# The scan of a recurrent state: four fused VectorE instructions per step for each of two halves, and read-out products by VectorE

## The chip, the cores and the metric

The kernel runs on one core of a Trainium2 chip. The metric is the device time in microseconds of one execution. Five engines of the core work side by side, each through its own list of instructions: TensorE (PE, its weight loads PEld), VectorE (DVE), ScalarE (ACT), GpSimd (POOL) and SyncE (SP), which here only issues transfers (DMAs). They wait for each other by semaphores. An instruction of VectorE that needs what an earlier one of VectorE wrote waits by a semaphore too.

## The reference

A decoder of four layers on 2 x 1024 tokens of 256 channels, twelve sublayers in all. The change is in the first, an attention of the RWKV kind. After projections of the tokens it runs this recurrence over the 1024 tokens, for 2 sequences x 16 heads, each with a state of 16 x 16:

```
def step(wkv, x):
    d, a, knt, rk, vt, rt = x
    tmp = jnp.einsum('bhj,bhjk->bhk', a * knt, wkv)
    wkv = d[..., None] * wkv - knt[..., None] * tmp[:, :, None, :] + vt[..., None] * rk[:, :, None, :]
    return (wkv, jnp.einsum('bhij,bhj->bhi', wkv, rt))
```

For each column k of the state: the old column is weighted by a·kn and summed over j to tmp; the new column is the old one times the decay, less kn times tmp, plus v times rk. The output of the token is the new state times r, summed over k. All in float32.

## The kernel before

The sublayers follow each other; each is a block of work with a barrier of all engines behind it. `rwkv` computes decay, a·kn (`akn`), kn, v, rk and r, stores them to DRAM as rows over time, calls `state_scan`, and loads what that stored as `out`.

`state_scan` lays the state over the partitions: 32 pairs of sequence and head (BH) times 4 groups (KG) of 4 columns k each (KD = 4). A partition thus holds 4 x 16 = 64 values of the state, which is one VectorE instruction of 128 x 64. Time is cut into 16 chunks (NSC) of 64 steps (SC). Two buffers (index u) alternate.

- SyncE loads a chunk with 24 DMAs: four tensors by j into `jin` (decay, akn, kn, v; L3442) and two by k into `kin` (rk, r; L3444), both with time innermost. In `jin[:, u, a, :, t]` the 16 values of a step are therefore 64 words apart. Chunk n's load waits until chunk n − 2 is scanned, read out and stored.
- GpSimd makes all v·rk of a chunk ahead (`make_add`, L3471, four instructions of 128 x 1024 into `add`) and, once a chunk is scanned, the products of all its states with r (`make_read`, L3480, four instructions into `read`).
- VectorE runs the recurrence, six instructions a step: the products of the state before with akn (L3534) and with decay (L3535), the sum of the first over j (L3537, a reduce 64 to 4), the decayed state plus `add` (L3539), kn times the sum (L3541), and the difference, which is the new state in `hist` (L3543). Each waits with `dve.wait_ge(step, ...)` for those whose results it reads. L3543 is needed by the next step's L3534.
- TensorE sums `read` over k and over the groups with a matrix of ones (L3502, 16 matmuls a chunk), ScalarE copies the sums from PSUM (L3514), SyncE stores them (L3449).

`hist_ready`, `add_ready`, `read_ready`, `sum_ready` and `out_ready` are counted once a chunk (or half chunk); a `Signal` begins with a credit, so that the first waits pass. VectorE's program is a hardware loop (`Fori`) over pairs of chunks, its body written out: 2 x 64 steps.

Of the kernel before, what the change touches and what calls it, by code (L numbers as in the profile page):

```python
# [11 lines left out]
ALU = mybir.AluOpType  # L12
# [3 lines left out]
P = 128  # L16
# [3282 lines left out]
SC = 64  # L3299
# [93 lines left out]
def state_scan(k, rows, out_rows):  # L3393
# [5 lines left out]


    nc = k.nc
    by_j = [rows[n].rearrange("(s j) t -> s j t", j=D) for n in ("decay", "akn", "kn", "v")]
    by_k = [rows[n].rearrange("(s k) t -> s k t", k=D) for n in ("rk", "r")]
    outs = out_rows.rearrange("(s j) t -> s j t", j=D)
    with k.sublayer("L0s") as (sb, sem):
        jin = sb("jin", [P, 2, 4, D, SC])
        kin = sb("kin", [P, 2, 2, KD, SC])
        add = sb("add", [P, 2, SC, KD, D])
        hist = sb("hist", [P, 2, SC, KD, D])
        read = sb("read", [P, SC, KD, D])  # L3410
        t_a, t_b, t_c, t_d = (sb(f"t{n}", [P, KD, D]) for n in range(4))
        t_s = sb("ts", [P, KD])
        pick = sb("pick", [P, BH])
        out = sb("out", [BH, 2, D, SC])
        step = sem("step")
        landed = [Signal(sem(f"landed{u}")) for u in range(2)]
        pick_landed = sem("pick_landed")
        add_ready, hist_ready, read_ready, sum_ready, out_ready = (
            Signal(sem(n)) for n in ("add_ready", "hist_ready", "read_ready", "sum_ready", "out_ready"))
        stored = Signal(sem("stored"), credit=32)  # L3420
        LOADS = 6 * KG
        HALF = 512 // D
        NH = SC // HALF
        state0 = hist[:, 1, SC - 1]

        with nc.Block() as block:
            @block.sync
            def _(sp):
                sp.dma_start(pick[:], k.inp["c_bh"]).then_inc(pick_landed, 16)
                for s in (*landed, stored):  # L3430
                    s.start(sp)

                def load(i, u):

                    n = i * 2 + u
                    hist_ready.wait(sp, n - 1)
                    read_ready.wait(sp, n - 1)
                    add_ready.wait(sp, n - 1)
                    for g in range(KG):
                        p = slice(g * BH, (g + 1) * BH)  # L3440
                        for a, src in enumerate(by_j):
                            sp.dma_start(jin[p, u, a], src[:, :, ds(n * SC, SC)]).then_inc(landed[u].sem, 16)  # L3442
                        for a, src in enumerate(by_k):
                            sp.dma_start(kin[p, u, a], src[:, g * KD:(g + 1) * KD, ds(n * SC, SC)]).then_inc(landed[u].sem, 16)  # L3444

                def store(i, u):
                    n = i * 2 + u
                    out_ready.wait(sp, (n + 1) * NH)
                    sp.dma_start(outs[:, :, ds(n * SC, SC)], out[:, u]).then_inc(stored.sem, 16)  # L3449

                load(0, 0)
                load(0, 1)
                with sp.Fori(0, NSC // 2 - 1) as i:
                    for u in range(2):
                        store(i, u)
                        load(i + 1, u)
                for u in range(2):
                    store(NSC // 2 - 1, u)
                stored.wait(sp, 16 * NSC)

            @block.gpsimd
            def _(pool):
                add_ready.start(pool)
                read_ready.start(pool)

                def make_add(i, u):
                    n = i * 2 + u
                    landed[u].wait(pool, (i + 1) * 16 * LOADS)
                    hist_ready.wait(pool, n - 1)
                    for c in range(KD):  # L3470
                        a = pool.tensor_tensor(add[:, u, :, c, :], jin[:, u, 3].rearrange("p j t -> p t j"),  # L3471
                                               kin[:, u, 0, c, :].unsqueeze(2).broadcast_to([P, SC, D]), ALU.mult)
                    a.then_inc(add_ready.sem, 1)

                def make_read(i, u):
                    n = i * 2 + u
                    hist_ready.wait(pool, n + 1)
                    sum_ready.wait(pool, n * NH)
                    for c in range(KD):
                        a = pool.tensor_tensor(read[:, :, c, :], hist[:, u, :, c, :], kin[:, u, 1, c, :].unsqueeze(2).broadcast_to([P, SC, D]), ALU.mult)  # L3480
                    a.then_inc(read_ready.sem, 1)

                make_add(0, 0)
                with pool.Fori(0, NSC // 2 - 1) as i:
                    make_add(i, 1)
                    make_read(i, 0)
                    make_add(i + 1, 0)
                    make_read(i, 1)
                make_add(NSC // 2 - 1, 1)
                make_read(NSC // 2 - 1, 0)  # L3490
                make_read(NSC // 2 - 1, 1)

            @block.tensor
            def _(pe):
                sum_ready.start(pe)
                pe.wait_ge(pick_landed, 16)
                with pe.Fori(0, NSC) as n:
                    read_ready.wait(pe, n + 1)
                    for half in range(NH):
                        out_ready.wait(pe, n * NH + half + 1 - NH)  # L3500
                        for c in range(KD):
                            mm = pe.matmul(k.ps[half][:BH, :], pick[:], read[:, ts(half, HALF), c, :], start=c == 0, stop=c == KD - 1)  # L3502
                        mm.then_inc(sum_ready.sem, 1)

            @block.scalar
            def _(act):
                out_ready.start(act)
                with act.Fori(0, NSC // 2) as i:
                    for u in range(2):
                        n = i * 2 + u  # L3510
                        stored.wait(act, (n - 1) * 16)
                        for half in range(NH):
                            sum_ready.wait(act, n * NH + half + 1)
                            act.activation(out[:, u, :, ts(half, HALF)], k.ps[half][:BH, :].rearrange("s (t j) -> s j t", j=D), ACT.Copy).then_inc(out_ready.sem, 1)  # L3514

            @block.vector
            def _(dve):
                hist_ready.start(dve)
                dve.memset(state0, 0.0).then_inc(step, 1)
                dve.wait_ge(step, 1)  # L3520
                with dve.Fori(0, NSC // 2) as i:
                    for u in range(2):
                        n = i * 2 + u
                        dve.sem_clear(step)
                        landed[u].wait(dve, (i + 1) * 16 * LOADS)
                        add_ready.wait(dve, n + 1)
                        read_ready.wait(dve, n - 1)
                        done = 0
                        for t in range(SC):
                            prev = hist[:, u, t - 1] if t else hist[:, 1 - u, SC - 1]  # L3530
                            row = lambda a: jin[:, u, a, :, t].unsqueeze(1).broadcast_to([P, KD, D])
                            if t:
                                dve.wait_ge(step, done)
                            dve.tensor_tensor(t_a[:], prev, row(1), ALU.mult).then_inc(step, 1)  # L3534
                            dve.tensor_tensor(t_b[:], prev, row(0), ALU.mult).then_inc(step, 1)  # L3535
                            dve.wait_ge(step, done + 1)
                            dve.tensor_reduce(t_s[:], t_a[:], AX.X, ALU.add).then_inc(step, 1)  # L3537
                            dve.wait_ge(step, done + 2)
                            dve.tensor_tensor(t_c[:], t_b[:], add[:, u, t], ALU.add).then_inc(step, 1)  # L3539
                            dve.wait_ge(step, done + 3)  # L3540
                            dve.tensor_tensor(t_d[:], row(2), t_s[:].unsqueeze(2).broadcast_to([P, KD, D]), ALU.mult).then_inc(step, 1)  # L3541
                            dve.wait_ge(step, done + 5)
                            last = dve.tensor_tensor(hist[:, u, t], t_c[:], t_d[:], ALU.subtract)  # L3543
                            last.then_inc(step, 1)
                            done += 6
                        dve.wait_ge(step, done)
                        dve.sem_inc(hist_ready.sem, 1)  # L3547


def rwkv(k):  # L3550
# [165 lines left out]
```

## Time and profile before

| | |
|---|---|
| median of 3 runs | 5993.31 us (5990.27 to 5995.56) |
| the profiled execution | 5992.27 us |
| its span, first to last instruction | 5990.5 us |
| VectorE busy in the span | 3151.1 us, 53% |
| TensorE busy | 3481.3 us, 58% |
| GpSimd busy | 595.6 us, 10% |
| L3534, L3535 (1024 each) | 314.1 and 318.2 us busy |
| L3471, L3480 (64 each, GpSimd) | 158.1 and 121.9 us busy |

Busy time of an engine adds up the durations of its instructions, overlaps counted once. The durations of instructions that follow each other on VectorE overlap, so that the mean of a group is not what each adds to the time: for that the starts in the timeline are read. The engines take turns as the bound in different sublayers, so that the shares of the whole span say little about one stage.

### The profile page before, as it was taken

How to read it: one execution, taken by the hardware profiler on the slowest of the kernel's cores; microseconds unless marked ns; L12 is line 12 of the kernel's file. 1: busy time of each engine (PE TensorE's matmuls, PEld its weight loads, DVE VectorE, ACT ScalarE, POOL GpSimd, SP SyncE). 2: the span in 40 equal slices, each digit the busy share in tenths (PEclk: the TensorE clock that was granted, in tenths of full speed). 3: DMA queues.
4: the chain of work that ended last, by engine and by line, in shares of the span. 5: the costliest groups of instructions: out<-in, count | busy, mean ns of one | idle time of the engine just before them, and what ended most of it. 6: DMA issues, size and time to landing. Idle time of an engine off the chain costs nothing. (4 is left out here: it accounts for less than half of the span.)

```text
span 5990.5 us, 63850 instructions
## 1 busy us (share of the span) xinstructions
PE 3481.3 (58%) x20012; PEld 2249.4 (38%) x20012; DVE 3151.1 (53%) x10041; ACT 1158.0 (19%) x3167; POOL 595.6 (10%) x372
## 2 busy tenths in 40 slices
PE   3640101101102693998668878447789585677997
PEld 1220000000000362887268855225445363453555
DVE  1219999999996372112346557776210003664562
ACT  1100000000000270222210017442111011241551
POOL 0001122112111002001121400000000112000000
PEclk8875555555556796999766668759689797788999
DMA  1020101111110002443000000000000132000000
GB/s 60 32 75 20 34 17 34 30 21 34 25 25 16 15 2 114 175 175 144 23 8 0 7 10 4 19 0 8 6 36 0 44 130 63 1 13 2 1 1 30
DMA packets 233710, 217.79 MB, mean 36 GB/s; under 512 B 179144, under 2 KB 213529, under 8 KB 228954
## 3 DMA queue, kind: packets, MB, share of 16 engines
q1 hardware_dynamic: 219226, 114.86, 7.0%
q0 software_dynamic: 14208, 99.63, 4.7%
q8 instruction: 126, 2.06, 0.1%
q14 instruction: 150, 1.23, 0.1%
HBM read 171.45 MB, written 42.99 MB: 36 GB/s over the span
## 5 line engine op out<-in xcount | busy, mean ns | idle before, releaser
L3502 PE MATMUL psum<-L0s_read,L0s_pick 128*32 128x512 f32 x256 | 149.5, 751 | 1335.8 <-POOL L0s_read L3480 1335.8
L3502 PEld LDWEIGHTS psum<-L0s_read,L0s_pick 128*32 128x32 f32 x256 | 32.8, 134 | 1452.4 <-issue 1452.4
L3534 DVE TENSOR_TENSOR L0s_t<-L0s_hist,L0s_jin 128x64 f32<-128x64 f32 x1024 | 314.1, 307 | 91.1 <-POOL L0s_add L3471 28.0
L3535 DVE TENSOR_TENSOR L0s_t<-L0s_hist,L0s_jin 128x64 f32<-128x64 f32 x1024 | 318.2, 311 | 0.0
L3514 ACT ACTIVATE L0s_out<-psum 32x512 f32<-32x512 f32 x32 | 18.8, 587 | 1508.0 <-PE psum L3502 1508.0
L2612 PE MATMUL psum<-L0f_xc,L0f_w 128*128 128x256 f32 x1344 | 299.3, 381 | 7.8 <-DMA L0f_w<-in_L_ffn_experts,L0f_experts 7.8
L3541 DVE TENSOR_TENSOR L0s_t<-L0s_jin,L0s_ts 128x64 f32<-128x64 f32 x1024 | 298.4, 291 | 0.0
L3543 DVE TENSOR_TENSOR L0s_hist<-L0s_t 128x64 f32<-128x64 f32 x1024 | 254.2, 248 | 35.2
L3539 DVE TENSOR_TENSOR L0s_t<-L0s_t,L0s_add 128x64 f32<-128x64 f32 x1024 | 271.8, 265 | 0.0
L2612 PEld LDWEIGHTS psum<-L0f_xc,L0f_w 128*128 128x128 f32 x1344 | 254.7, 191 | 41.9 <-issue 8.2
L2654 DVE TENSOR_TENSOR L0f_inner_h<-psum,L0f_gated 128x256 f32<-128x256 f32 x168 | 71.3, 424 | 363.8 <-ACT L0f_gated L2632 363.7
L3471 POOL TENSOR_TENSOR L0s_add<-L0s_jin,L0s_kin 128x1024 f32<-128x1024 f32 x64 | 158.1, 2499 | 848.5 <-DMA L0s_kin<-L0a_rows_r 848.5
L3191 PE MATMUL psum<-L1a_pick,L1a_qk 128*128 128x8 f32 x1088 | 208.5, 337 | 47.9 <-POOL L1a_qk L3170 47.9
L3191 PEld LDWEIGHTS psum<-L1a_pick,L1a_qk 128*128 128x128 f32 x1088 | 207.2, 300 | 49.6 <-DMA L1a_spread<-in_c_spread 48.2
L2793 PE MATMUL psum<-L2r_h,L2r_w 128*128 128x512 f32 x512 | 220.8, 593 | 3.1 <-ACT L2r_h L2814 3.1
L3537 DVE TENSOR_REDUCE L0s_ts<-L0s_t 128x4 f32<-128x64 f32 x1024 | 216.7, 212 | 0.0
L3210 PE MATMUL psum<-L1a_attnT,L1a_spread 128*128 128x128 f32 (+1 forms) x1088 | 172.1, 328 | 45.1 <-DVE L1a_pv L3283 23.5
L3480 POOL TENSOR_TENSOR L0s_read<-L0s_hist,L0s_kin 128x1024 f32<-128x1024 f32 x64 | 121.9, 1934 | 761.6 <-DVEq L3547 761.6
L2821 DVE COPY L2f_logits<-psum 128x32 f32 x4 | 0.8, 192 | 354.0 <-PE psum L2801 354.0
L3170 POOL TENSOR_TENSOR L1a_qk<-L1a_qs,L1a_ks 128x2176 f32<-128x2176 f32 x32 | 143.5, 4506 | 435.4 <-SPq L3160 277.3
L3210 PEld LDWEIGHTS psum<-L1a_attnT,L1a_spread 128*128 128x128 f32 (+1 forms) x1088 | 162.2, 237 | 59.4 <-DVE L1a_pv L3283 26.6
L274 PE MATMUL psum<-ident,xr 128*128 128x128 f32 x352 | 90.9, 352 | 154.8 <-DVE xr L239 99.1
(813 smaller groups left out, 7528.8 us busy)
## 6 DMA issues: line engine op xcount, KB each, us to landing
L2f_w<-in_L_ffn_eW POOLq DMA_DIRECT2D x16, 1024.0 KB, 8.5
L0s_jin<-L0a_rows_decay SPq DMA_DIRECT2D x64, 128.0 KB, 3.0
L0s_jin<-L0a_rows_akn SPq DMA_DIRECT2D x64, 128.0 KB, 3.2
L0s_jin<-L0a_rows_kn SPq DMA_DIRECT2D x64, 128.0 KB, 3.4
L0s_jin<-L0a_rows_v SPq DMA_DIRECT2D x64, 128.0 KB, 3.3
L0f_slot_rows<-L0f_slots_zero SPq DMA_DIRECT2D x6, 1024.0 KB, 8.7
L0f_x<-L0f_slot_rows SPq DMA_DIRECT2D x24, 256.0 KB, 9.4
L0f_out_rows<-L0f_y SPq DMA_DIRECT2D x24, 256.0 KB, 9.5
```

The lines of the kernel that those rows point to most:

```text
L2612: mm = pe.matmul(k.ps[m % 4][:, ts(half, ST)], v[:, u, c, ts(m, P)], xc[:, u, c, :], start=c == 0, stop=c == CH - 1)
L2793: mm = pe.matmul(k.ps[m % 4], w2[:, c, ts(m, P)], h1[:, c, :], start=c == 0, stop=c == MH8 - 1)
L3191: mm = pe.matmul(s_banks[u][:, t, ts(c, HC)], qk[:, u, c, t, :], pick[:], start=True, stop=True)
L3210: mm = pe.matmul(k.ps[1 + n % 4][:, ts(t % 4, P)], spread[:rows, c, t % 8, :], attnT[:rows, t // 8, :], start=True, stop=True)
L3471: a = pool.tensor_tensor(add[:, u, :, c, :], jin[:, u, 3].rearrange("p j t -> p t j"), kin[:, u, 0, c, :].unsqueeze(2).broadcast_to([P, SC ...
L3502: mm = pe.matmul(k.ps[half][:BH, :], pick[:], read[:, ts(half, HALF), c, :], start=c == 0, stop=c == KD - 1)
L3534: dve.tensor_tensor(t_a[:], prev, row(1), ALU.mult).then_inc(step, 1)
L3535: dve.tensor_tensor(t_b[:], prev, row(0), ALU.mult).then_inc(step, 1)
L3537: dve.tensor_reduce(t_s[:], t_a[:], AX.X, ALU.add).then_inc(step, 1)
L3539: dve.tensor_tensor(t_c[:], t_b[:], add[:, u, t], ALU.add).then_inc(step, 1)
L3541: dve.tensor_tensor(t_d[:], row(2), t_s[:].unsqueeze(2).broadcast_to([P, KD, D]), ALU.mult).then_inc(step, 1)
L3543: last = dve.tensor_tensor(hist[:, u, t], t_c[:], t_d[:], ALU.subtract)
```

## The change

GpSimd has no work in the scan any more; `add` and the four scratch tiles are gone. The four k rows of a partition are worked in two halves (g = 0, 1) of KH = 2 rows, each with a scratch `parts[g]` of four planes of 2 x 16 and a semaphore `step[g]`. A step is four rounds, and in each round the instruction is given first for half 0, then for half 1:

1. Planes 0 and 1 are the old state times akn and times decay (`jin` is loaded in the order akn, decay, kn, v so that the two stand together), one instruction.
2. Plane 0 summed over j, with its sign turned, goes to `kin[:, u, 0, ks, t]`: `kin` has a third row for it, ahead of rk and r.
3. Planes 2 and 3 are kn times that sum and v times rk, one instruction.
4. Planes 1, 2 and 3 are summed into `hist`, one reduce of 3 values an output.

When a chunk is scanned, VectorE itself makes the four read-out products. Before it copies a chunk's sums, ScalarE waits for the store of the chunk before, where it waited for the one before that.

```
                     hist_ready.wait(sp, n - 1)
                     read_ready.wait(sp, n - 1)
-                    add_ready.wait(sp, n - 1)
...
-                            sp.dma_start(kin[p, u, a], src[:, g * KD:(g + 1) * KD, ds(n * SC, SC)]).then_inc(landed[u].sem, 16)
+                            sp.dma_start(kin[p, u, 1 + a], src[:, g * KD:(g + 1) * KD, ds(n * SC, SC)]).then_inc(landed[u].sem, 16)
...
-            @block.gpsimd
-            def _(pool):
...
-                        stored.wait(act, (n - 1) * 16)
+                        stored.wait(act, n * 16)
...
+                def make_read(n, u):
+                    hist_ready.wait(dve, n + 1)
+                    sum_ready.wait(dve, n * NH)
+                    for c in range(KD):
+                        a = dve.tensor_tensor(read[:, :, c, :], hist[:, u, :, c, :], kin[:, u, 2, c, :].unsqueeze(2).broadcast_to([P, SC, D]), ALU.mult)
+                    a.then_inc(read_ready.sem, 1)
...
-                            dve.tensor_tensor(t_a[:], prev, row(1), ALU.mult).then_inc(step, 1)
-                            dve.tensor_tensor(t_b[:], prev, row(0), ALU.mult).then_inc(step, 1)
-                            dve.wait_ge(step, done + 1)
-                            dve.tensor_reduce(t_s[:], t_a[:], AX.X, ALU.add).then_inc(step, 1)
-                            dve.wait_ge(step, done + 2)
-                            dve.tensor_tensor(t_c[:], t_b[:], add[:, u, t], ALU.add).then_inc(step, 1)
-                            dve.wait_ge(step, done + 3)
-                            dve.tensor_tensor(t_d[:], row(2), t_s[:].unsqueeze(2).broadcast_to([P, KD, D]), ALU.mult).then_inc(step, 1)
-                            dve.wait_ge(step, done + 5)
-                            last = dve.tensor_tensor(hist[:, u, t], t_c[:], t_d[:], ALU.subtract)
-                            last.then_inc(step, 1)
-                            done += 6
-                        dve.wait_ge(step, done)
+                            halves = [(g, slice(g * KH, (g + 1) * KH)) for g in range(2)]
+                            for g, ks in halves:
+                                if t:
+                                    dve.wait_ge(step[g], 4 * t)
+                                dve.tensor_tensor(parts[g][:, 0:2], prev[:, ks].unsqueeze(1).broadcast_to([P, 2, KH, D]),
+                                                  jin[:, u, 0:2, :, t].unsqueeze(2).broadcast_to([P, 2, KH, D]), ALU.mult).then_inc(step[g], 1)
+                            for g, ks in halves:
+                                dve.wait_ge(step[g], 4 * t + 1)
+                                dve.tensor_reduce(kin[:, u, 0, ks, t], parts[g][:, 0], AX.X, ALU.add, negate=True).then_inc(step[g], 1)
+                            for g, ks in halves:
+                                dve.wait_ge(step[g], 4 * t + 2)
+                                dve.tensor_tensor(parts[g][:, 2:4], jin[:, u, 2:4, :, t].unsqueeze(2).broadcast_to([P, 2, KH, D]),
+                                                  kin[:, u, 0:2, ks, t].unsqueeze(3).broadcast_to([P, 2, KH, D]), ALU.mult).then_inc(step[g], 1)
+                            for g, ks in halves:
+                                dve.wait_ge(step[g], 4 * t + 3)
+                                dve.tensor_reduce(hist[:, u, t, ks, :], parts[g][:, 1:4].rearrange("p s k j -> p k j s"), AX.X, ALU.add).then_inc(step[g], 1)
+                        for g in range(2):
+                            dve.wait_ge(step[g], 4 * SC)
                         dve.sem_inc(hist_ready.sem, 1)
+                        make_read(n, u)
```

## Rows read from the trace of the kernel before

**Rows 1.** Span and mean granted clock of the core:

```profile
core 0: 5990.5 us, clock 0.748
```

**Rows 2.** The page's forty slices, VectorE's busy tenths:

```profile
DVE  1219999999996372112346557776210003664562
```

**Rows 3.** Scan's stretch: us; PE, PEld, DVE, ACT, POOL busy (instructions), PE clock, DMA:

```profile
448.20:1882.90 1434.70, 139.70 (x240) 30.66 (x240) 1336.26 (x6144) 17.60 (x30) 262.66 (x120) 0.54 0.12 25
```

**Rows 4.** Timeline of one undisturbed step: start us, duration us, engine, line:

```profile
800.15 0.27 DVE L3534 TENSOR_TENSOR L0s_t<-L0s_hist,L0s_jin 128x64 f32<-128x64 f32 x1
800.34 0.26 DVE L3535 TENSOR_TENSOR L0s_t<-L0s_hist,L0s_jin 128x64 f32<-128x64 f32 x1
800.51 0.21 DVE L3537 TENSOR_REDUCE L0s_ts<-L0s_t 128x4 f32<-128x64 f32 x1
800.64 0.21 DVE L3539 TENSOR_TENSOR L0s_t<-L0s_t,L0s_add 128x64 f32<-128x64 f32 x1
800.78 0.25 DVE L3541 TENSOR_TENSOR L0s_t<-L0s_jin,L0s_ts 128x64 f32<-128x64 f32 x1
801.06 0.22 DVE L3543 TENSOR_TENSOR L0s_hist<-L0s_t 128x64 f32<-128x64 f32 x1
801.32 0.27 DVE L3534 TENSOR_TENSOR L0s_t<-L0s_hist,L0s_jin 128x64 f32<-128x64 f32 x1
```

**Rows 5.** The same view of VectorE, before and after a chunk's end:

```profile
526.83 0.22 DVE L3543 TENSOR_TENSOR L0s_hist<-L0s_t 128x64 f32<-128x64 f32 x1
...
531.50 0.23 DVE L3543 TENSOR_TENSOR L0s_hist<-L0s_t 128x64 f32<-128x64 f32 x1
...
533.91 1.99 DVE L3535 TENSOR_TENSOR L0s_t<-L0s_hist,L0s_jin 128x64 f32<-128x64 f32 x1
```

**Rows 6.** All instructions on the scan's scratch tiles: count, duration ns min/median/max, starts:

```profile
L3534 DVE TENSOR_TENSOR L0s_t<-L0s_hist,L0s_jin x1024: 264/266/2568, 448.2 to 1881.7; 128x64 f32<-128x64 f32 x171
L3535 DVE TENSOR_TENSOR L0s_t<-L0s_hist,L0s_jin x1024: 251/258/2554, 448.4 to 1881.9; 128x64 f32<-128x64 f32 x171
L3537 DVE TENSOR_REDUCE L0s_ts<-L0s_t x1024: 203/211/218, 448.6 to 1882.1; 128x4 f32<-128x64 f32 x171
L3539 DVE TENSOR_TENSOR L0s_t<-L0s_t,L0s_add x1024: 206/214/2387, 448.7 to 1882.2; 128x64 f32<-128x64 f32 x171
L3541 DVE TENSOR_TENSOR L0s_t<-L0s_jin,L0s_ts x1024: 244/251/2518, 448.8 to 1882.3; 128x64 f32<-128x64 f32 x171
L3543 DVE TENSOR_TENSOR L0s_hist<-L0s_t x1024: 224/225/2474, 449.1 to 1882.6; 128x64 f32<-128x64 f32 x171
```

**Rows 7.** The same view: what ended VectorE's idle time there, us, times:

```profile
  POOL L0s_add L3471: 28.0, 1
  DMA L0a_rows_v<-L0a_v: 25.2, 7
  DVE L0s_hist L3543: 3.3, 8
```

**Rows 8.** Timelines of all engines, at the scan's start, the second chunk, the end:

```profile
438.29 9.80 POOL L3471 TENSOR_TENSOR L0s_add<-L0s_jin,L0s_kin 128x1024 f32<-128x1024 f32 x4 [437.82 <-DMA L0s_kin<-L0a_rows_r]
...
551.02 0.64 SPq L3442 DMA_DIRECT2D L0s_jin<-L0a_rows_decay  x1
...
568.63 9.92 POOL L3471 TENSOR_TENSOR L0s_add<-L0s_jin,L0s_kin 128x1024 f32<-128x1024 f32 x4 [29.07 <-DMA L0s_kin<-L0a_rows_r]
...
1882.99 7.56 POOL L3480 TENSOR_TENSOR L0s_read<-L0s_hist,L0s_kin 128x1024 f32<-128x1024 f32 x4 [73.97 <-DVEq L3547]
```

**Rows 9.** VectorE's timeline in a later stage, two short reduces in turn:

```profile
5540.57 0.16 DVE L2225 TENSOR_REDUCE L3x_a_negmax<-L3x_a_less 128x2 f32<-128x6 f32 x1
5540.65 0.16 DVE L2229 TENSOR_REDUCE L3x_a_total<-L3x_a_sums 128x4 f32<-128x16 f32 x1
```

**Rows 10.** Groups by form of the kernel, VectorE: busy us, mean ns, idle before:

```profile
L3287 DVE TENSOR_REDUCE L1a_qT<-L1a_pv 128x2176 f32 x24 | 93.6, 3901 | 3.7 <-DVE L1a_pv L3283 1.9
...
L1571 DVE TENSOR_TENSOR L3a_a_prob<-L3a_a_prob,L3a_band 128x1024 f32<-128x1024 f32 x56 | 65.4, 1208 | 17.7 <-ACT L3a_a_prob L1551 17.7
...
L3265 DVE TENSOR_REDUCE L1a_top<-L1a_s 128x16 f32<-128x272 f32 x16 | 9.7, 609 | 0.5
```

More of the change, by code:

```diff
@@ L3401, in state_scan @@
     nc = k.nc
-    by_j = [rows[n].rearrange("(s j) t -> s j t", j=D) for n in ("decay", "akn", "kn", "v")]
+    by_j = [rows[n].rearrange("(s j) t -> s j t", j=D) for n in ("akn", "decay", "kn", "v")]
     by_k = [rows[n].rearrange("(s k) t -> s k t", k=D) for n in ("rk", "r")]
@@ L3406, in state_scan @@
         jin = sb("jin", [P, 2, 4, D, SC])
-        kin = sb("kin", [P, 2, 2, KD, SC])
-        add = sb("add", [P, 2, SC, KD, D])
+        kin = sb("kin", [P, 2, 3, KD, SC])
         hist = sb("hist", [P, 2, SC, KD, D])
         read = sb("read", [P, SC, KD, D])
-        t_a, t_b, t_c, t_d = (sb(f"t{n}", [P, KD, D]) for n in range(4))
-        t_s = sb("ts", [P, KD])
+        KH = KD // 2
+        parts = [sb(f"parts{i}", [P, 4, KH, D]) for i in range(2)]
         pick = sb("pick", [P, BH])
         out = sb("out", [BH, 2, D, SC])
-        step = sem("step")
+        cleared = sem("cleared")
+        step = [sem(f"step{i}") for i in range(2)]
         landed = [Signal(sem(f"landed{u}")) for u in range(2)]
         pick_landed = sem("pick_landed")
-        add_ready, hist_ready, read_ready, sum_ready, out_ready = (
-            Signal(sem(n)) for n in ("add_ready", "hist_ready", "read_ready", "sum_ready", "out_ready"))
+        hist_ready, read_ready, sum_ready, out_ready = (Signal(sem(n)) for n in ("hist_ready", "read_ready", "sum_ready", "out_ready"))
         stored = Signal(sem("stored"), credit=32)
@@ L3459, in _ @@
                 stored.wait(sp, 16 * NSC)
-            @block.gpsimd
-            def _(pool):
[L3463 to L3491, printed above, removed]
             @block.tensor
@@ L3517, in _ @@
             def _(dve):
-                hist_ready.start(dve)
-                dve.memset(state0, 0.0).then_inc(step, 1)
-                dve.wait_ge(step, 1)
+                for x in (hist_ready, read_ready):
+                    x.start(dve)
+                def make_read(n, u):
[4 more added lines that the diff above has]
+                    a.then_inc(read_ready.sem, 1)
+                dve.memset(state0, 0.0).then_inc(cleared, 1)
+                dve.wait_ge(cleared, 1)
                 with dve.Fori(0, NSC // 2) as i:
@@ L3523, in _ @@
                         n = i * 2 + u
-                        dve.sem_clear(step)
+                        for i2 in range(2):
+                            dve.sem_clear(step[i2])
                         landed[u].wait(dve, (i + 1) * 16 * LOADS)
-                        add_ready.wait(dve, n + 1)
-                        read_ready.wait(dve, n - 1)
-                        done = 0
                         for t in range(SC):
                             prev = hist[:, u, t - 1] if t else hist[:, 1 - u, SC - 1]
-                            row = lambda a: jin[:, u, a, :, t].unsqueeze(1).broadcast_to([P, KD, D])
-                            if t:
-                                dve.wait_ge(step, done)
-                            dve.tensor_tensor(t_a[:], prev, row(1), ALU.mult).then_inc(step, 1)
-                            dve.tensor_tensor(t_b[:], prev, row(0), ALU.mult).then_inc(step, 1)
-                            dve.wait_ge(step, done + 1)
-                            dve.tensor_reduce(t_s[:], t_a[:], AX.X, ALU.add).then_inc(step, 1)
-                            dve.wait_ge(step, done + 2)
-                            dve.tensor_tensor(t_c[:], t_b[:], add[:, u, t], ALU.add).then_inc(step, 1)
-                            dve.wait_ge(step, done + 3)
-                            dve.tensor_tensor(t_d[:], row(2), t_s[:].unsqueeze(2).broadcast_to([P, KD, D]), ALU.mult).then_inc(step, 1)
-                            dve.wait_ge(step, done + 5)
-                            last = dve.tensor_tensor(hist[:, u, t], t_c[:], t_d[:], ALU.subtract)
-                            last.then_inc(step, 1)
-                            done += 6
@@ L3546, in _ @@
-                        dve.wait_ge(step, done)
+                            halves = [(g, slice(g * KH, (g + 1) * KH)) for g in range(2)]
[4 more added lines that the diff above has]
+                                                  jin[:, u, 0:2, :, t].unsqueeze(2).broadcast_to([P, 2, KH, D]), ALU.mult).then_inc(step[g], 1)
```

## The prediction

> **What bounds the kernel now.** First I read the granted clock and span [rows 1]: one core, 5990.5 us, inside a profiled execution of 5992.27 us. Next come the forty slices of the page [rows 2]: VectorE (DVE) stands at 9 tenths or more from the fourth to the twelfth slice, of 150 us each. That plateau is the state scan. The next view, busy time by stretch, sizes it [rows 3]: from 448.2 to 1882.9 us VectorE runs 6144 instructions (16 chunks of 64 steps of 6) in 1434.7 us, a quarter of the kernel. All of it is ordered behind VectorE: nothing of the next sublayer starts before the scan is stored, so every us of the scan is a us of the kernel.
>
> The timeline of one step [rows 4] shows what a step is made of. From one L3534 to the next is 1.17 us. More exactly, four undisturbed steps, from the L3543 at 526.83 to that at 531.50 [rows 5], are 4.67 us, or 1.168 each. So 1024 steps are 1196 us. In a row of the timeline the second number is the duration, but the next instruction mostly starts before it is over. Two cases are to be told apart:
> - Free: the next instruction does not need this one. L3534 (266 ns) to L3535: about 185 ns; L3535 (258) to L3537: 175; L3537 (211) to L3539: 130; L3539 (214) to L3541: 135 [rows 4, 6]. Duration less 80 ns.
> - Dependent: L3541 (251) to L3543: 280 ns; L3543 (225) to the next L3534: 257. Duration plus 30.
> Two dependent hops per step cost some 220 ns over the free rate.
>
> The rest of the scan: the boundary rows [rows 7] are 25.2 us for seven returns of the loop and 3.3 for eight other chunk changes, 28.5 together. 1434.7 − 1196 − 28.5 = 210 us are left. They are lost while GpSimd works: at 533.91 an L3535 takes 1.99 us instead of 0.26 [rows 5], and the longest of each two-source line is 2.4 to 2.6 us where its median is 0.21 to 0.27, while the reduce L3537 never takes over 0.22 [rows 6]. GpSimd is busy 262.7 us in the stretch [rows 3], so it takes 0.8 us from VectorE for each of its own.
>
> **The change part by part.**
>
> *GpSimd's 128 instructions go.* With them go the 210 us. Also at the start: the first L3534 waits from the landing of chunk 0 (GpSimd starts at 438.29 [rows 8]) to 448.20, for the 28.0 us of which GpSimd is named the releaser [rows 6, 7]: 9.9 us earlier. The first loads themselves are the same 24 DMAs.
>
> *Six instructions per step become eight*, four fused ones for each of two halves (two of a group's four k rows). I price them by the rows nearest in form, contiguous reads at the slope that two rows give: L1571 [rows 10], 1024 elements in 1208 ns, against L3539, 64 in 214 ns, is 1.035, and L3543, 64 in 225, 1.02; I use 1.04 ns an element.
> - A, decay and a·kn products: 2 × 2 × 16 = 64 elements, one source contiguous, the other (jin) 64 words apart. That is the form of L3534 and L3535: 266 and 258 ns, so 186 and 178 free.
> - B, the sum to −tmp: 32 elements contiguous. L3537 is 211 ns for 64; less 32 × 1.04 is 178, free 98. Can so short a pair of wait and instruction follow that fast? A reduce of 6 elements (158 ns) is followed after 80 ns by one with a wait before it [rows 9], so I take 98.
> - C, the outer products kn·(−tmp) and v·rk: 64 elements, jin hopping, the other source one word repeated 16 times. L3541 is that: 251, free 171.
> - D, the sum of three planes: 96 elements read, 32 written, each element 32 words from the one before. This is the one operation with no twin in the scan. The bounds: a contiguous read is 145 + 96 × 1.04 = 245 ns (from L3537). The rows of strided reduces [rows 10] are L3287, 2176 elements 128 words apart, 3901 ns, and L3265, 272 elements 16 words apart, 609 ns: a slope of 1.73 ns an element over 139. Its step of 32 words lies between these two, so I take 139 + 96 × 1.73 = 305, free 225.
>
> Lay them out in order, each at the later of "free after the one before" and "own half's previous end + 30": A0 0, A1 186, B0 364, B1 474 (waits for A1's end at 444), C0 572, C1 743, D0 914, D1 1139, next A0 1364. The end of D0 (1219 + 30) is earlier than that. So the halves hide the latency but for 12 ns, and the engine is now held by its own rate: 1.364 us a step against 1.168. 1024 × 1.364 = 1396.7 us, 201 us more than the undisturbed 1196. The elements tell why: before 6 × 64 = 384 per step, after 64 + 32 + 64 + 96 per half, 512, and two more fixed costs.
>
> The Trainium skill has a rule that speaks against such a change, in "VectorE: DVE Perf Modes", section "The DRAIN you can't avoid" and its rules for kernel authors: after each VectorE instruction the pipe empties before the next starts, so keep the count of instructions low rather than the count of waits. Taken as whole durations laid end to end it would make the new step 2 × (262 + 178 + 251 + 305) = 1992 ns. The trace disagrees with that reading (the old step's six durations are 1425 ns and it takes 1168); what it keeps of the rule is a fixed part of some 65 ns for each instruction that no second half hides.
>
> *The read-out products move to VectorE:* 4 instructions of 1024 elements per chunk, 64 in all, rows of 16 contiguous words by a repeated word. Like L1571, 1208 ns [rows 10], free 1.128: 72.2 us, all on the path, since they stand in VectorE's order ahead of the next chunk. Upper bound: the repeated word or the row jumps cost like a hop, 151 + 1024 × 1.73 = 1922, free 1.84: 46 us more. The lower is the value taken: a contiguous read is the fastest in these rows. What is behind them: chunk n+1's first A. TensorE's matmuls, ScalarE and the store stay beside the next chunk of some 90 us.
>
> *Loads and waits.* SP waits for one signal less. Chunk n's buffers come free with its read-out, now as before in the first 10 us of chunk n+1; the 24 loads go from 551.02, and the data are there at 568.63, where GpSimd's L3471 starts [rows 8]. That is 37 us after the chunk began at 532, of some 90: hidden; ScalarE's wait, now for the store of the chunk before, is met a chunk earlier too. The loop's return I keep at 28.5 us in all. Each first read-out product waits for the last D, 110 ns × 16 = 2 us.
>
> *Sum.* 1396.7 + 72.2 + 28.5 + 2 = 1499.4 us from the first A to the last read-out product. Before, the same way is 448.20 to the end of GpSimd's last four L3480 at 1890.55 [rows 8]: 1442.4. So +57.0, less 9.9 at the start: +47.1. The tail behind it (matmuls, copy, store) is the same. 5992.3 + 47.1 = 6039.4; the median of the runs shown is 1 us above the profiled execution, so 6040.
>
> **The rivals.**
> - *Fast planes* (faster). D reads its three planes at the contiguous 1.04 ns. D is then 245, free 165, the step 1.244, −123 us: 5917. For it: only three elements are summed per output, unlike 17 in L3287 and L3265. Against it: both of those, at 16 and 128 words, agree on 1.73, and A's hop (266 against 225 for L3543) shows the same +0.65. It decides from where D costs less than 1.49 ns an element (47.1 us / 1024 / 192 = 0.24 below 1.73).
> - *Issue floor.* No pair of wait and instruction goes faster than the 130 ns of L3537 to L3539, the shortest seen in the scan. B is then 130, the step 1.416, +53 us: 6093. Against it: the 80 ns of [rows 9], though one pair there is no sustained stream.
> - *Slow read-out products*, at the upper bound above: 6086.
> - *Dear small steps.* D's hop costs twice the extra seen, 2 × 0.69 over 1.04: 66 ns per D, +135 us: 6175. Against it L3265, whose step is smaller still and costs no more. The skill, in "Vector Engine (DVE) Microarchitecture Reference", section "Measured stream behaviour on trn2", has small non-adjacent steps dearer than large ones, 2.50 ns an element at a step of 24 words; by that figure as an estimate the kernel would take some 6190 us.
>
> **How the numbers follow.** The forecast has 0.62, fast planes 0.13, the issue floor 0.12, slow read-out 0.08, dear small steps 0.05. A measurement of this kernel can tell about 0.2% (12 us) from no change. Slower: all but fast planes, and less a part for a forecast whose errors add up to 35 us the other way (each 10 ns in a step is 10 us): 0.82. Faster: fast planes, of which a part would stop half way: 0.12. Same 0.06. The range: from 5990, where the forecast's own terms end (step 1.32), to 6105, past the issue floor and slow read-out; the fast planes, the dear steps and both mid rivals together lie outside.
>
> **What would show each step.** The new profile should have D near 305 ns, A near 262, C 251, B 178; A0 to A0 1.36 us; the product on VectorE 1.21 us; no GpSimd row in the scan and no VectorE row of 1.8 us and up in it but the products; the first A at 438.3; the last D and read-out products some 1500 us later. I am wrong if D's duration is below 280, if the instructions of the two halves follow each other in less than duration − 80, or if gaps appear that no own half's wait explains.

## The result, and the profile after

The changed kernel takes 5913.3 us (median of four runs, 5911.6 to 5914.8) against 5992.9: ratio 0.9867, 95% interval 0.985 to 0.9884. It is 80 us faster, where 47 us slower was forecast. The time lies 4 us from the rival *fast planes* (5917), which had a chance of 0.13. The profiled execution has a span of 5909.4 us.

The forty slices, VectorE and GpSimd (compare [rows 2]):

```profile
DVE  1219999999994562113245648666300103654662
POOL 0000000000000002002033300000000202000000
```

GpSimd is gone from the scan and VectorE's plateau ends about half a slice earlier.

All instructions on the scan's scratch tiles, and the read-out products: count, duration in ns (min/median/max), first and last start, forms. Compare [rows 6]:

```profile
L3507 DVE TENSOR_TENSOR L0s_parts<-L0s_hist,L0s_jin x2048: 243/259/280, 442.5 to 1803.4; 128x64 f32<-128x64 f32 x187
L3511 DVE TENSOR_REDUCE L0s_kin<-L0s_parts x2048: 168/189/200, 442.9 to 1803.7; 128x2 f32<-128x32 f32 x187
L3514 DVE TENSOR_TENSOR L0s_parts<-L0s_jin,L0s_kin x2048: 240/257/274, 443.1 to 1803.9; 128x64 f32<-128x64 f32 x187
L3518 DVE TENSOR_REDUCE L0s_hist<-L0s_parts x2048: 239/253/270, 443.4 to 1804.3; 128x32 f32<-128x96 f32 x187
...
L3491 DVE TENSOR_TENSOR L0s_read<-L0s_hist,L0s_kin x64: 1217/1219/1227, 523.2 to 1808.6; 128x1024 f32<-128x1024 f32 x64
```

These are A, B, C, D in turn, and the products. The longest A or C is 280 ns; before, two-source instructions went up to 2568. The line to look at is D (L3518): 253 ns, not 305.

VectorE's timeline, the third chunk's first instruction and its end, and one step of a later chunk (start us, duration us; two halves of a round are merged as x2). Compare [rows 4, 5]:

```profile
613.37 0.44 DVE L3507 TENSOR_TENSOR L0s_parts<-L0s_hist,L0s_jin 128x64 f32<-128x64 f32 x2
...
692.39 0.44 DVE L3507 TENSOR_TENSOR L0s_parts<-L0s_hist,L0s_jin 128x64 f32<-128x64 f32 x2
...
694.07 4.63 DVE L3491 TENSOR_TENSOR L0s_read<-L0s_hist,L0s_kin 128x1024 f32<-128x1024 f32 x4 [0.33 <-DVEq L3521]
698.61 0.45 DVE L3507 TENSOR_TENSOR L0s_parts<-L0s_hist,L0s_jin 128x64 f32<-128x64 f32 x2
...
800.25 0.43 DVE L3518 TENSOR_REDUCE L0s_hist<-L0s_parts 128x32 f32<-128x96 f32 x2
800.59 0.44 DVE L3507 TENSOR_TENSOR L0s_parts<-L0s_hist,L0s_jin 128x64 f32<-128x64 f32 x2
800.93 0.32 DVE L3511 TENSOR_REDUCE L0s_kin<-L0s_parts 128x2 f32<-128x32 f32 x2
801.17 0.43 DVE L3514 TENSOR_TENSOR L0s_parts<-L0s_jin,L0s_kin 128x64 f32<-128x64 f32 x2
801.51 0.42 DVE L3518 TENSOR_REDUCE L0s_hist<-L0s_parts 128x32 f32<-128x96 f32 x2
```

From the first A of the chunk (613.37) to its last (692.39) there are 63 steps in 79.02 us: 1.254 us a step. A pair of D takes 0.34 us from its start to the next pair's, the same as A's and C's; a pair of B takes 0.24. The four products take 4.54 us. No gap of 3.6 us at a return of the loop is left; what ended VectorE's idle time between 440 and 1890 us shows it (compare [rows 7]; total us, times, longest):

```profile
DVE L0s_parts L3507 <- DMA L0s_kin<-L0a_rows_r: 17.6, 1, 17.6
DVE L0s_read L3491 <- DVEq L3521: 8.1, 16, 0.7
```

From the first A (442.51) to the end of the last product (1809.83) it is 1367.3 us, where 1499.4 were forecast: 1024 × 1.254 = 1284 of steps, 16 × 4.54 = 73 of products, and 10 left for all chunk changes, of which 8.1 are the waits ahead of the products (0.5 us each, where 0.11 was forecast).

### The profile page after: what moved, and what is told of

Same layout as the page of the kernel before. It is cut to its first block and busy times, and to the rows that moved or that the text cites. A ratio compares the mean times of both kernels' runs of the same rounds, so it can differ in the third digit from the quotient of the medians.

```text
span 5909.4 us, 65780 instructions
## 1 busy us (share of the span) xinstructions
PE 3477.3 (59%) x20012; PEld 2243.3 (38%) x20012; DVE 3174.5 (54%) x12153; ACT 1159.0 (20%) x3167; POOL 316.3 (5%) x244
## 5 line engine op out<-in xcount | busy, mean ns | idle before, releaser
L3507 DVE TENSOR_TENSOR L0s_parts<-L0s_hist,L0s_jin 128x64 f32<-128x64 f32 x2048 | 444.0, 259 | 17.6 <-DMA L0s_kin<-L0a_rows_r 17.6
L3514 DVE TENSOR_TENSOR L0s_parts<-L0s_jin,L0s_kin 128x64 f32<-128x64 f32 x2048 | 440.2, 257 | 0.0
L3518 DVE TENSOR_REDUCE L0s_hist<-L0s_parts 128x32 f32<-128x96 f32 x2048 | 431.9, 253 | 0.0
L3511 DVE TENSOR_REDUCE L0s_kin<-L0s_parts 128x2 f32<-128x32 f32 x2048 | 315.9, 186 | 0.0
L2513 POOL DMA_INDIRECT L0f_slot_rows<-L0f_send_rows,L0f_slots x32 | 31.2, 974 | 2248.1 <-DVE L0f_send_rows L2506 2239.3
L2619 PE MATMUL psum<-L0f_w,L0f_inner_h 128*128 128x256 f32 x672 | 149.0, 379 | 0.0
L2793 PEld LDWEIGHTS psum<-L2r_h,L2r_w 128*128 128x128 f32 x512 | 96.9, 190 | 127.0 <-issue 120.5
L2619 PEld LDWEIGHTS psum<-L0f_w,L0f_inner_h 128*128 128x128 f32 x672 | 127.7, 190 | 17.4
```

The costliest lines, as they stand in the source:

```text
L2619: mm = pe.matmul(out_bank[u][:, ts(a, C)], inner_h[:, u, m, ts(a, P)], w2[:, u, m, :], start=m == 0, stop=m == MI - 1)
L2793: mm = pe.matmul(k.ps[m % 4], w2[:, c, ts(m, P)], h1[:, c, :], start=c == 0, stop=c == MH8 - 1)
L3507: dve.tensor_tensor(parts[g][:, 0:2], prev[:, ks].unsqueeze(1).broadcast_to([P, 2, KH, D]), jin[:, u, 0:2, :, t].unsqueeze(2).broadcast_to ...
L3511: dve.tensor_reduce(kin[:, u, 0, ks, t], parts[g][:, 0], AX.X, ALU.add, negate=True).then_inc(step[g], 1)
L3514: dve.tensor_tensor(parts[g][:, 2:4], jin[:, u, 2:4, :, t].unsqueeze(2).broadcast_to([P, 2, KH, D]), kin[:, u, 0:2, ks, t].unsqueeze(3).br ...
L3518: dve.tensor_reduce(hist[:, u, t, ks, :], parts[g][:, 1:4].rearrange("p s k j -> p k j s"), AX.X, ALU.add).then_inc(step[g], 1)
```

## The experiments

Each ratio is to the kernel before, run beside it on the same chip. Differences between two experiments, or to the changed kernel, are of medians; taken from the ratios they come out the same within 3 us.

**What a reduce over planes costs.** A block of instructions behind the scan of the changed kernel, each form on a line of its own, none dependent on another.

```
+                    dve.tensor_reduce(outs[2][:, r, :32], planes(3, 32, 32), AX.X, ALU.add)   # 3 planes, 32 words apart, 32 sums
...
+                    dve.tensor_reduce(outs[6][:, r, :32], planes(4, 32, 32), AX.X, ALU.add)   # 4 planes
...
+                    dve.tensor_reduce(outs[10][:, r, :32], planes(17, 32, 32), AX.X, ALU.add) # 17 planes
```

> The changed kernel with a block of VectorE instructions added behind the scan, each form twelve times and none needed by another: reduces that read contiguously, and reduces that sum n planes which lie 16, 32, 64 or 128 words apart (n from 2 to 17), and products of 64 elements with one source contiguous, hopping 64 words, or one word repeated. Its total time says nothing; the durations do. Theory 1 (few planes are cheap): three planes cost about 1.1 ns an element at every step (32 x 3 elements: 250 ns), and the price climbs with the number of planes to 1.73 ns at 17 (32 x 17 elements: about 1080 ns), whatever the step. Theory 2 (the step decides): 32 words are cheap and 16 and 128 dear, so 3 planes at 16 or 128 words cost about 305 ns (16 outputs: 222 ns) and 17 planes at 32 words about 750 ns. Theory 3 (the fixed part is smaller): 96 strided elements cost 1.73 each over a fixed part of some 87 ns; then 2 planes cost 198 ns and 4 planes 308 ns, and 5 planes 364 ns.

The forms in the order of their lines: 32 sums of 3 adjacent words; of 3 planes 16 words apart (16 sums), 32, 64 and 128 apart; then at 32 words 2, 4, 5, 6, 8 and 17 planes; 17 planes at 128 and at 16 words; 17 adjacent words; 6 sums of 16 adjacent words and of 16 planes; and products of 64 elements, of which two are shown: all words adjacent, and one source hopping 64 words every element. Durations in ns, min/median/max:

```profile
L3542 DVE TENSOR_REDUCE L0p_o<-L0p_src x12: 241/250/260, 1828.1 to 1901.7; 128x32 f32<-128x96 f32 x12
L3543 DVE TENSOR_REDUCE L0p_o<-L0p_src x12: 196/202/214, 1828.3 to 1901.9; 128x16 f32<-128x48 f32 x12
L3544 DVE TENSOR_REDUCE L0p_o<-L0p_src x12: 250/258/271, 1828.4 to 1902.0; 128x32 f32<-128x96 f32 x12
L3545 DVE TENSOR_REDUCE L0p_o<-L0p_src x12: 250/258/272, 1828.6 to 1902.1; 128x32 f32<-128x96 f32 x12
L3546 DVE TENSOR_REDUCE L0p_o<-L0p_src x12: 248/257/270, 1828.7 to 1902.3; 128x32 f32<-128x96 f32 x12
L3547 DVE TENSOR_REDUCE L0p_o<-L0p_src x12: 207/216/229, 1828.9 to 1902.5; 128x32 f32<-128x64 f32 x12
L3548 DVE TENSOR_REDUCE L0p_o<-L0p_src x12: 355/364/377, 1829.0 to 1902.6; 128x32 f32<-128x128 f32 x12
L3549 DVE TENSOR_REDUCE L0p_o<-L0p_src x12: 409/419/432, 1829.3 to 1902.9; 128x32 f32<-128x160 f32 x12
...
L3552 DVE TENSOR_REDUCE L0p_o<-L0p_src x12: 1048/1058/1077, 1830.5 to 1904.1; 128x32 f32<-128x544 f32 x12
L3553 DVE TENSOR_REDUCE L0p_o<-L0p_src x12: 1049/1058/1070, 1831.5 to 1905.1; 128x32 f32<-128x544 f32 x12
L3554 DVE TENSOR_REDUCE L0p_o<-L0p_src x12: 594/603/615, 1832.4 to 1906.0; 128x16 f32<-128x272 f32 x12
L3555 DVE TENSOR_REDUCE L0p_o<-L0p_src x12: 706/716/728, 1833.0 to 1906.5; 128x32 f32<-128x544 f32 x12
L3556 DVE TENSOR_REDUCE L0p_o<-L0p_src x12: 241/248/261, 1833.6 to 1907.2; 128x6 f32<-128x96 f32 x12
L3557 DVE TENSOR_REDUCE L0p_o<-L0p_src x12: 300/308/320, 1833.7 to 1907.3; 128x6 f32<-128x96 f32 x12
L3558 DVE TENSOR_TENSOR L0p_o<-L0p_src x12: 214/223/236, 1834.0 to 1907.5; 128x64 f32<-128x64 f32 x12
L3559 DVE TENSOR_TENSOR L0p_o<-L0p_src,L0p_wide x12: 255/266/276, 1834.1 to 1907.7; 128x64 f32<-128x64 f32 x12
```

Three planes cost 258 ns, adjacent words 250, whatever the step from 32 to 128 words, and 48 elements 16 words apart cost 202 where theory 2 had 222: theory 2 falls. The price does not climb evenly, as theory 1 had it, but jumps: over a fixed 145 ns, two and three planes are (216 − 145) / 64 = 1.1 and 113 / 96 = 1.2 ns an element, four are 219 / 128 = 1.71, five 1.71, seventeen 913 / 544 = 1.68. Theory 3 said 308 for four and 364 for five planes; they took 364 and 419. And the same 96 elements in sixteen planes (L3557) cost 308 ns, close to the 305 that I had forecast for D, while in sixteen adjacent words (L3556) they cost 248. So of theory 1 the core stands: the number of planes decides, with the switch between three and four, which was measured at a distance of 32 words.

**The switch in the scan itself.** `parts` gets a fifth plane, filled with zeros once, and the last reduce of a step sums it as a fourth.

```
-parts[g][:, 1:4].rearrange("p s k j -> p k j s")
+parts[g][:, 1:5].rearrange("p s k j -> p k j s")
```

> The changed kernel, whose last reduce of a step sums a fourth plane that is all zeros: 32 more elements for each half. If the price of an element switches between three planes and four, as in the separate forms (258 ns for 32 x 3, 364 ns for 32 x 4, the same step of 32 words), D goes from 253 to about 360 ns, + 107 x 2048 = + 219 us, some 6132 us. Rival (the price is one of steps in memory, and 32 words are cheap here for another reason): 32 elements at 1.1 ns, + 35 ns, + 72 us, some 5985 us.

It took 6130.0 us (ratio 1.0229, 1.0212 to 1.0246).

```profile
L3520 DVE TENSOR_REDUCE L0s_hist<-L0s_parts x2048: 344/359/371, 441.6 to 2018.6; 128x32 f32<-128x128 f32 x187
```

D is 359 ns instead of 253, and the kernel 217 us slower than the changed one: the switch, in place. With one plane more the change would have lost 137 us.

**What the halves are worth.**

```
-        KH = KD // 2
+        KH = KD
...
-            for g in range(2)]
+            for g in range(1)]
```

> The changed kernel without the halves: four fused instructions a step over all four k rows, each waiting for the one before. If the halves hide the latency: A is 151 + 128 x 1.69 = 367 ns, B 211, C 352, D 145 + 192 x 1.1 = 356, each + 30 for the dependence, 1.41 us a step against 1.254: + 160 us, some 6073 us, ratio to the kernel before 1.013. Rival: the gain came from the smaller number of instructions, and half as many again gain more: a fixed part of some 65 ns saved four times, - 260 ns a step, about 5650 us.

6143.4 us, ratio 1.0254 (1.0237 to 1.0271). One step, from the timeline:

```profile
800.12 0.37 DVE L3518 TENSOR_REDUCE L0s_hist<-L0s_parts 128x64 f32<-128x192 f32 x1
800.52 0.37 DVE L3507 TENSOR_TENSOR L0s_parts<-L0s_hist,L0s_jin 128x128 f32<-128x128 f32 x1
800.93 0.22 DVE L3511 TENSOR_REDUCE L0s_kin<-L0s_parts 128x4 f32<-128x64 f32 x1
801.19 0.37 DVE L3514 TENSOR_TENSOR L0s_parts<-L0s_jin,L0s_kin 128x128 f32<-128x128 f32 x1
801.59 0.37 DVE L3518 TENSOR_REDUCE L0s_hist<-L0s_parts 128x64 f32<-128x192 f32 x1
```

Each instruction starts some 35 ns after the end of the one before; a step is 1.47 us. That is the forecast's side, with its size somewhat larger than I had it (+230 us on the changed kernel against +160): the four instructions last 375, 221, 371 and 372 ns by their medians, 53 more than forecast in all, and the hops between them are 5 ns longer each. Fewer instructions with every wait exposed are slower than more of them in two chains. The rival falls.

**The six instructions, all on VectorE.**

```
-            @block.gpsimd
...
+                        make_add(i, u)
                         add_ready.wait(dve, n + 1)
...
+                        make_read(n, u)
```

> The kernel before with its six instructions a step, but GpSimd's two sets of products (v x rk ahead of a chunk, the read-out behind it) by VectorE, four instructions of 1024 elements each per chunk and set. If the removed GpSimd work alone is the gain: - 210 us of stalls, + 16 x 9.1 = 146 us of products, - 25 us of loop returns that the queued products cover, - 8 us at the ends: - 97 us, some 5896 us, ratio 0.984, so below the changed kernel. Rival (the fused step is the gain): 1.168 us a step stay, the stalls were waits that come back in another form, and it is no faster than the kernel before.

5933.9 us, ratio 0.9903 (0.9887 to 0.992).

```profile
L3491 DVE TENSOR_TENSOR L0s_add<-L0s_jin,L0s_kin x64: 1866/1889/1955, 442.0 to 1749.3; 128x1024 f32<-128x1024 f32 x64
...
L3516 DVE TENSOR_TENSOR L0s_t<-L0s_hist,L0s_jin x1024: 264/266/280, 449.3 to 1824.7; 128x64 f32<-128x64 f32 x171
```

The stalls are gone (at most 280 ns), and 58 us of the 80 come without any fused step. I had said 97; the difference is L3491, which reads jin with 64 words between elements and takes 1889 ns, not the 1219 of the read-out products: 64 × 0.67 = 43 us. The fused step adds 21 us to the gain. Each of its steps is longer (1.254 us against 1.168, 88 us in all), but it needs no v·rk products, which take 7.3 us a chunk here (442.0 to 449.3), 117 in all. Of the 29 between the two 21 are seen, and 4 more go to longer waits ahead of the read-out products (8.1 us against 4.1). At the forecast D of 305 ns, 2048 × 52 ns = 106 us more, it would have lost.

**The read-out products back on GpSimd.**

```
+            @block.gpsimd
...
-                        make_read(n, u)
```

> The changed kernel with the read-out products back on GpSimd, the fused step kept. VectorE is spared 16 x 5.6 = 90 us, and pays 0.8 to 0.85 of GpSimd's 15 x 7.6 us in stalls (97 us) and eight loop returns without queued products to cover them (+ 25 us); end + 3: + 35 us, some 5948 us, ratio 0.9925. If GpSimd's work costs VectorE nothing here, it is 65 us faster than the changed kernel, some 5850 us, ratio 0.976. In either case the return of the loop shows as a gap of about 3.6 us again if it was the queued products that covered it.

5941.6 us, ratio 0.9912 (0.9896 to 0.9929): 28 us behind the changed kernel.

```profile
L3516 DVE TENSOR_TENSOR L0s_parts<-L0s_hist,L0s_jin x2048: 243/257/1990, 441.2 to 1831.1; 128x64 f32<-128x64 f32 x187
...
L3527 DVE TENSOR_REDUCE L0s_hist<-L0s_parts x2048: 237/252/266, 442.1 to 1832.1; 128x32 f32<-128x96 f32 x187
...
  remote: 24.5, 7
...
  DVE L0s_hist L3527: 3.1, 8
```

The stalls are back in A (up to 1990 ns) and not in the reduce D (266 at most). The last two rows are what ended VectorE's idle time before A: the seven returns of the loop, 24.5 us, and the eight other chunk changes, 3.1. They are back as in [rows 7], and the six instructions with their products on VectorE have no such gap either: so it was the products, queued on VectorE for 4.6 us, that covered the returns. The account from the first A (441.2) to the last product's end (1838.2 + 1.9) is 1398.9 us, 31.6 more than with the products on VectorE. Of the profiled execution (5949.9 us, the slowest of the four): products and the gaps ahead of them off, −73 − 8; returns +28; the last GpSimd products +8; so the stalls are 77 us, 0.67 of 15 × 7.6 us of GpSimd's work. That is less than the 0.8 to 0.85 I gave, and one reason is in the timeline: at every second chunk VectorE stands in the loop's return while GpSimd works (609.10 to 612.36 below). Seven times 3.3 us off GpSimd's 114 leave 91, and 77 is 0.85 of them.

```profile
609.10 7.62 POOL L3468 TENSOR_TENSOR L0s_read<-L0s_hist,L0s_kin 128x1024 f32<-128x1024 f32 x4 [79.65 <-DVEq L3530]
612.36 2.58 DVE L3516 TENSOR_TENSOR L0s_parts<-L0s_hist,L0s_jin 128x64 f32<-128x64 f32 x2 [3.49 <-remote]
```

**jin by time, through ScalarE.** ScalarE, busy for 17.6 us in the whole scan, copies each chunk of jin so that the 16 values of a step stand together, and A and C read the copy (the cut shows A).

```
+        jt = sb("jt", [P, 2, SC, 4, D])
+                    act.activation(jt[:, u].rearrange("p t a j -> p t (a j)"), jin[:, u].rearrange("p a j t -> p t (a j)"), ACT.Copy).then_inc(turned.sem, 1)
...
-jin[:, u, 0:2, :, t].unsqueeze(2)
+jt[:, u, t, 0:2, :].unsqueeze(2)
```

> The changed kernel, and ScalarE copies each landed chunk of jin into a tile with time outermost and j innermost, so that A and C read 16 adjacent words and not words 64 apart. If the hop is what they pay for (266 to 223 ns in A, 261 to 226 in C in the separate forms): 2 x (43 + 35) = 156 ns a step, - 160 us, + 5 us at the start for the first copy: some 5758 us, ratio 0.961; A about 222, C about 223 ns, the step 1.10 us. Rival (the instructions are held by their fixed part and the rate of wait and instruction): the durations fall but the starts stay 170 ns apart, and the time stays within 20 us of 5913. A second rival: ScalarE's copy, some 4096 hopping elements, disturbs VectorE as GpSimd's work did: stalls of us in A and C while it runs.

5755.1 us, ratio 0.9603 (0.9587 to 0.9619), 158 us below the changed kernel.

```profile
L3524 DVE TENSOR_TENSOR L0s_parts<-L0s_hist,L0s_jt x2048: 205/216/228, 448.6 to 1650.1; 128x64 f32<-128x64 f32 x187
...
L3531 DVE TENSOR_TENSOR L0s_parts<-L0s_jt,L0s_kin x2048: 214/218/224, 449.1 to 1650.6; 128x64 f32<-128x64 f32 x187
...
L3481 ACT ACTIVATE L0s_jt<-L0s_jin x16: 7131/7197/7212, 441.4 to 1534.4; 128x4096 f32<-128x4096 f32 x16
```

A falls from 259 to 216 ns and C from 257 to 218, and neither maximum shows a stall though ScalarE works 7.2 us per chunk beside them. A step is 1.10 us (timeline), as forecast. The hop was what they paid for; both rivals fall.

**The six instructions with the same layout.** v·rk goes into the slots of hist that the chunk's states overwrite.

> The six instructions a step with all products on VectorE, and jin laid out by time through ScalarE as in the kernel beside it; v x rk is written into the slots of hist that the states of the chunk overwrite. Against the same kernel with jin as loaded (5934 us, step 1.168 us, v x rk 1889 ns): the two first products 266 and 258 to about 223, L3541's to 226: - 103 ns a step, - 105 us; v x rk at the contiguous 1219 ns: - 43 us; + 5 at the start: some 5791 us, so slower than the fused form with the same layout by some 30 us. Rival: the fused form's gain on the six came only from v x rk, which hops in the six (1889 ns) and is summed cheaply in D; with that hop gone the two are equal within 10 us.

5774.6 us, ratio 0.9635 (0.9618 to 0.9651). The six in this layout gain 159 us on the six as loaded (143 forecast) and stay 20 us behind the fused form, as they were before (21). So the rival, that the two draw level within 10 us, falls, though 20 is less than the 30 or so forecast: the six gained more, as their step went from 1.168 to 1.05 us (timeline), where 1.065 was forecast.

**A with k inside.**

```
-dve.tensor_tensor(parts[g][:, 0:2], prev[:, ks].unsqueeze(1).broadcast_to([P, 2, KH, D]),
-                  jin[:, u, 0:2, :, t].unsqueeze(2).broadcast_to([P, 2, KH, D]), ALU.mult)
+dve.tensor_tensor(parts[g][:, 0:2].rearrange("p a k j -> p a j k"), prev[:, ks].rearrange("p k j -> p j k").unsqueeze(1).broadcast_to([P, 2, D, KH]),
+                  jin[:, u, 0:2, :, t].unsqueeze(3).broadcast_to([P, 2, D, KH]), ALU.mult)
```

> The changed kernel, whose instruction A goes through its 64 elements with j outside and the half's two k rows inside: the state and the result alternate between two rows 16 words apart, and each word of jin is read twice in a row, so that it hops every second element. If alternating between few rows is cheap on any port, and only jin's hops count: A falls from 259 to about 240 ns, - 40 us, some 5875 us. Rival (cheap is only what a reduce reads): state, result and jin all hop now, A 290 ns or more, + 60 us and up, some 5975 us.

5866.7 us, ratio 0.9788 (0.9772 to 0.9804): 47 us below the changed kernel, by the order of one instruction's elements. The gain is what half of jin's hops would give (A fell by 43 ns with all of them gone, jin by time), so that the changing between two rows, of the source and of the result, costs nothing that is seen here. But the run changes all three walks at once and does not price them one by one.

```profile
L3507 DVE TENSOR_TENSOR L0s_parts<-L0s_hist,L0s_jin x2048: 246/258/274, 440.9 to 1756.6; 128x64 f32<-128x64 f32 x187
...
800.54 0.39 DVE L3507 TENSOR_TENSOR L0s_parts<-L0s_hist,L0s_jin 128x64 f32<-128x64 f32 x2
800.84 0.32 DVE L3511 TENSOR_REDUCE L0s_kin<-L0s_parts 128x2 f32<-128x32 f32 x2
```

A pair of A now takes 0.30 us from start to start instead of 0.34, 47 / 2048 = 23 ns for each. Yet the median duration of A stays at 258 ns: I had forecast 240; only the time came out near (5875). A duration alone does not give the rate.

## Why the prediction was wrong, point by point

- *What bounds the kernel*: stands. VectorE's scan carries the whole difference; outside it the profiled executions differ by 5 us before the scan (its memset comes at 424.78 instead of 420.10) and 0.4 behind it.
- *GpSimd's stalls, 210 us, go*: stands, the largest instruction but the products is 280 ns.
- *The fused step, 1.364 us*: this step failed, by its term D. I took 1.73 ns an element from sums over 17 planes, and checked only that the distance between planes lay between two measured ones. The number of planes was the other thing in which D differs from those rows. I named it in the rival's favour and gave it too little weight. Three planes cost what adjacent words do within 8 ns. D is 253 ns, 1.13 ns an element over 145, where the sum had 305. A pair of D takes 0.34 us for the 0.45 forecast: about −110 ns a step. The other pairs: A 0.34 for 0.364, B 0.24 for 0.208, C 0.34 for 0.342, together near nothing. The step measured 1.254, so (1.364 − 1.254) × 1024 = 113 us.
- *Loop returns, 28.5 us kept*: this failed as well. With four long products queued on VectorE ahead of the return they cost nothing. The wait of each first product was mis-sized the other way (8.1 us in all for 2). All chunk changes together are 10 us instead of 30.5: −20 us. The run with the products back on GpSimd shows the cover.
- *Products, 72.2 us*: 73 measured. *Start*, 9.9 us earlier: from the memset to the first A it is 17.7 us instead of 28.1, so 10.4. *Loads hidden*: yes, VectorE never waits for one after the first.
- Sum: 6039 − 113 − 20 + 5 (the later start of the whole scan) = 5911 for the profiled execution, which took 5911.6 us. The memset that starts the scan comes between 420.1 and 424.8 us in the ten profiles, earliest in the one of the kernel before; why is open.
- The rivals: *issue floor* is out, if only just: in the step shown, its halves taken apart, the second B starts at 801.06 and the first C at 801.17, 0.11 us later, where 0.13 would be the floor, and the pair of B takes 0.24 where 0.26 would. *Slow read-out* is out (1219 ns). *Dear small steps* is out (with 17 planes 32 words cost 1058 ns as 128 do, and 16 words 1.68 ns an element). *Fast planes* took place, and its 5917 is close partly by luck: it kept the loop returns.

The Trainium skill bears on D in "Vector Engine (DVE) Microarchitecture Reference", section "Measured stream behaviour on trn2", by a sentence that I left out: a one-source instruction whose reads alternate between two regions every element ran at the full read rate, so that the penalty is not simply one per hop. The traces here agree for two planes (216 ns for 64 elements) and carry it on to three.

Still open is why the switch lies between three and four. It does not depend on the distance (16, 32, 64 and 128 words tried with three planes, 16, 32 and 128 with 17), and no run here tells the mechanism.

## What to carry to other kernels

An operation that the trace does not show is to be matched in every dimension of its access, the count of the innermost one too. Where it isn't, and the sign of the forecast hangs on it, the other end deserves more than a chance of 0.13. In these runs time on VectorE was set by how elements are walked: before instructions are counted or fused, make each source walk adjacent words, or, in a reduce, at most three rows in turn; an idle engine can do the transposing copy. Two independent chains of dependent instructions hid the waits here, and a few long instructions before the loop's return hid the return.

## What the runs showed of the hardware that was not expected

- A VectorE reduce over planes: 1.1 to 1.2 ns an element up to three planes, 1.7 from four on (258 ns against 364 for 32 sums). The distance made no difference where it was varied: 16 to 128 words with three planes and with seventeen.
- GpSimd products stall VectorE's two-source instructions (0.26 to 1.99 us) and not its reduces (218 ns at most), while ScalarE's copies of jin, 7.2 us each, stall neither (228 ns and 260 at most).
- The loop's return, 3.6 us in [rows 7], shows as no gap behind 4.6 us of queued work.
- An instruction's duration can stay (258 ns) while the next starts 20 ns sooner.
